# Attention products in full fp32 in place of three rounded passes

## The diff under test

The four kinds of product and their counterparts in the setup for the class row are each one matmul on fp32 operands. ScalarE's copies write fp32 tiles; VectorE's splits of xT, g, v, pT and of the constant operands are gone, and TensorE waits for ScalarE's copy instead. A semaphore is added for the class column of xT. The experts, the dispatch and the combination keep `mm3`.

```diff
-        qk_hi = keep("qk_hi", [P, C, D], f32r)
-        qk_lo = keep("qk_lo", [P, C, D], f32r)
-        wvT_hi = keep("wvT_hi", [P, C, D], f32r)
-        wvT_lo = keep("wvT_lo", [P, C, D], f32r)
+        qk = keep("qk", [P, C, D])
+        wvT = keep("wvT", [P, C, D])
...
+            def mm(o, w, x, first, last):
+                return nc.tensor.matmul(o, w, x, start=first, stop=last)
...
             def attn_g(g, b):
                 n, k = g * G + b, b % 2
-                pe.wait_ge(xT_split, n + 1)
+                pe.wait_ge(xT_copied, n + 1)
                 for c2 in range(C):
                     for c in range(C):
-                        m = mm3(bank(2)[:, c2 * NQ:(c2 + 1) * NQ], qk_hi[:, c, c2 * P:(c2 + 1) * P],
-                                qk_lo[:, c, c2 * P:(c2 + 1) * P], xT_hi[:, k, c, 0:NQ], xT_lo[:, k, c, 0:NQ],
-                                c == 0, c == C - 1)
+                        m = mm(bank(2)[:, c2 * NQ:(c2 + 1) * NQ], qk[:, c, c2 * P:(c2 + 1) * P], xT[:, k, c, 0:NQ],
+                               c == 0, c == C - 1)
                 m.then_inc(g_ready, 1)
...
             def attn_out(g, b):
                 n, k = g * G + b, b % 2
-                pe.wait_ge(pT_split, n + 1)
-                pe.wait_ge(v_split, n + 1)
+                pe.wait_ge(pT_copied, n + 1)
+                pe.wait_ge(v_copied, n + 1)
...
-            def attn_front(g, b):
-                n, k = g * G + b, b % 2
-                dve.wait_ge(xT_rounded, n + 1)
-                lo(xT_lo[:, k, :, 0:NQ], bank(k).rearrange("p (c n) -> p c n", c=C), xT_hi[:, k, :, 0:NQ])\
-                    .then_inc(xT_split, 1)
-
-            def attn_g(g, b):
-                dve.wait_ge(g_rounded, g * G + b + 1)
-                STT(g_lo[:, :, :], bank(2).rearrange("p (c n) -> p c n", c=C), SCALE, f(g_hi[:, :, :]),
-                    ALU.mult, ALU.subtract).then_inc(g_split, 1)
-
-            def attn_v(g, b):
-                k = b % 2
-                dve.wait_ge(v_rounded, g * G + b + 1)
-                lo(v_lo[:, k, :, :], bank(3).rearrange("p (r n) -> p r n", r=R), v_hi[:, k, :, :])\
-                    .then_inc(v_split, 1)
...
-            def attn_pT(g, b):
-                dve.wait_ge(pT_rounded, g * G + b + 1)
-                lo(pT_lo[:, :, :], bank(6).rearrange("p (r n) -> p r n", r=R), pT_hi[:, :, :]).then_inc(pT_split, 1)
```

More of the change, by code:

```diff
@@ L88, in vit_tower @@
         hcls_b = keep("hcls_b", [P, D])
-        xcls_hi = keep("xcls_hi", [P, C, 2], f32r)
-        xcls_lo = keep("xcls_lo", [P, C, 2], f32r)
+        xcls = keep("xcls", [P, C, 2])
         ycls3 = keep("ycls3", [3, D], f32r)
@@ L148, in vit_tower @@
         wq_n, wk_n, wv_n, sn_n, b1_n, sgam, gg, clsrow, junk, ssq, snorm, srin, cst, cmv, cve, csq, csc, \
-            xc, xc_hi, xc_lo, gc_hi, gc_lo, cf, yc, yc_hi, yc_lo, y3, cmax, cnegm, csumc, cexpT = phase(
+            xc, xcT, gcT, cf, yc, yc_hi, yc_lo, y3, cmax, cnegm, csumc, cexpT = phase(
                 ("wq_n", [P, C, D], f32), ("wk_n", [P, C, D], f32), ("wv_n", [P, C, D], f32),
@@ L155, in vit_tower @@
                 ("csq", [P, 4], f32), ("csc", [P, 8], f32),
-                ("xc", [P, D], f32), ("xc_hi", [P, C, P], f32r), ("xc_lo", [P, C, P], f32r),
-                ("gc_hi", [P, C, P], f32r), ("gc_lo", [P, C, P], f32r), ("cf", [P, 4], f32),
+                ("xc", [P, D], f32), ("xcT", [P, C, P], f32), ("gcT", [P, C, P], f32), ("cf", [P, 4], f32),
                 ("yc", [P, D], f32), ("yc_hi", [P, C, P], f32r), ("yc_lo", [P, C, P], f32r),
@@ L160, in vit_tower @@
                 ("csumc", [P, 1], f32), ("cexpT", [P, E], f32))
[L161 to L166, removed]
+        xhat, xT, gT, masked, sm, _, v, prob, pT, base = phase(
+            ("xhat", [P, 2, R, D], f32), ("xT", [P, 2, C, NT], f32), ("gT", [P, C, NQ], f32),
+            ("masked", [P, R, NT], f32), ("sm", [P, R, NT], f32), ("first_lsb", [P, 488], f32),
+            ("v", [P, 2, R, D], f32), ("prob", [P, 2, R, NT], f32),
+            ("pT", [P, R, NQ], f32), ("base", [P, R, D], f32))
         y, yT_hi, yT_lo, lsb, dT, y_hi, y_lo, d_hi, d3 = phase(
@@ L228, in vit_tower @@
         xT_ready = sem("xT_ready")
-        xT_rounded = sem("xT_rounded")
-        xT_split = sem("xT_split")
+        xT_copied = sem("xT_copied")
         g_ready = sem("g_ready")
-        g_rounded = sem("g_rounded")
-        g_split = sem("g_split")
+        g_copied = sem("g_copied")
         v_ready = sem("v_ready")
-        v_rounded = sem("v_rounded")
-        v_split = sem("v_split")
+        v_copied = sem("v_copied")
+        xcls_copied = sem("xcls_copied")
         scores_ready = sem("scores_ready")
@@ L244, in vit_tower @@
         pT_ready = sem("pT_ready")
-        pT_rounded = sem("pT_rounded")
-        pT_split = sem("pT_split")
+        pT_copied = sem("pT_copied")
         attn_ready = sem("attn_ready")
@@ L536, in _ @@
             for c in range(C):
-                mm3(bank(1)[:, 0:D], xc_hi[:, c, :], xc_lo[:, c, :], wvT_hi[:, c, :], wvT_lo[:, c, :],
-                    c == 0, c == C - 1)
+                mm(bank(1)[:, 0:D], xcT[:, c, :], wvT[:, c, :], c == 0, c == C - 1)
             for c2 in range(C):
                 for c in range(C):
-                    m = mm3(bank(2)[:, c2 * P:(c2 + 1) * P], qk_hi[:, c, c2 * P:(c2 + 1) * P],
-                            qk_lo[:, c, c2 * P:(c2 + 1) * P], xc_hi[:, c, :], xc_lo[:, c, :],
-                            c == 0, c == C - 1)
+                    m = mm(bank(2)[:, c2 * P:(c2 + 1) * P], qk[:, c, c2 * P:(c2 + 1) * P], xcT[:, c, :],
+                           c == 0, c == C - 1)
             m.then_inc(pe_setup, 1)
@@ L547, in _ @@
             for c in range(C):
-                m = mm3(bank(3)[:, 0:P], gc_hi[:, c, :], gc_lo[:, c, :], xc_hi[:, c, :], xc_lo[:, c, :],
-                        c == 0, c == C - 1)
+                m = mm(bank(3)[:, 0:P], gcT[:, c, :], xcT[:, c, :], c == 0, c == C - 1)
             m.then_inc(pe_setup, 1)
@@ L579, in attn_xT @@
                 if b >= 2:
-                    pe.wait_ge(xT_split, n - 1)
+                    pe.wait_ge(xT_copied, n - 1)
                 for r in range(R):
@@ L599, in attn_v @@
                 if b >= 1:
-                    pe.wait_ge(v_split, n)
+                    pe.wait_ge(v_copied, n)
                 for r in range(R):
                     for c in range(C):
-                        m = mm3(bank(3)[:, r * D:(r + 1) * D], xT_hi[:, k, c, r * P:(r + 1) * P],
-                                xT_lo[:, k, c, r * P:(r + 1) * P], wvT_hi[:, c, :], wvT_lo[:, c, :],
-                                c == 0, c == C - 1)
+                        m = mm(bank(3)[:, r * D:(r + 1) * D], xT[:, k, c, r * P:(r + 1) * P], wvT[:, c, :],
+                               c == 0, c == C - 1)
                 m.then_inc(v_ready, 1)
@@ L609, in attn_scores @@
                 n, k = g * G + b, b % 2
-                pe.wait_ge(g_split, n + 1)
+                pe.wait_ge(g_copied, n + 1)
+                pe.wait_ge(xcls_copied, n + 1)
                 if b >= 1:
@@ L614, in attn_scores @@
                     for c in range(C):
-                        m = mm3(bank(4 + r)[:, 0:NT], g_hi[:, c, r * P:(r + 1) * P],
-                                g_lo[:, c, r * P:(r + 1) * P], xT_hi[:, k, c, :], xT_lo[:, k, c, :],
-                                c == 0, c == C - 1)
+                        m = mm(bank(4 + r)[:, 0:NT], gT[:, c, r * P:(r + 1) * P], xT[:, k, c, :],
+                               c == 0, c == C - 1)
                 m.then_inc(scores_ready, 1)
@@ L636, in attn_out @@
                     for r2 in range(R):
-                        m = mm3(bank(7)[:, r * D:(r + 1) * D], pT_hi[:, r2, r * P:(r + 1) * P],
-                                pT_lo[:, r2, r * P:(r + 1) * P], v_hi[:, k, r2, :], v_lo[:, k, r2, :],
-                                r2 == 0, r2 == R - 1)
+                        m = mm(bank(7)[:, r * D:(r + 1) * D], pT[:, r2, r * P:(r + 1) * P], v[:, k, r2, :],
+                               r2 == 0, r2 == R - 1)
                 m.then_inc(attn_ready, 1)
@@ L904, in _ @@
             act.wait_ge(pe_setup, 1)
-            copy(qk_hi[:, :, :], bank(0).rearrange("p (c n) -> p c n", c=C)).then_inc(act_setup, 1)
-            copy(wvT_hi[:, :, :], bank(1).rearrange("p (c n) -> p c n", c=C)).then_inc(act_setup, 1)
+            copy(qk[:, :, :], bank(0).rearrange("p (c n) -> p c n", c=C)).then_inc(act_setup, 1)
+            copy(wvT[:, :, :], bank(1).rearrange("p (c n) -> p c n", c=C)).then_inc(act_setup, 1)
             act.wait_ge(pe_setup, 2)
@@ L912, in _ @@
             copy(b1T[:, :], bank(0)[:, D:D + E * J])
-            copy(xc_hi[:, :, :], bank(0)[:, 0:D].rearrange("p (c n) -> p c n", c=C)).then_inc(act_setup, 1)
+            copy(xcT[:, :, :], bank(0)[:, 0:D].rearrange("p (c n) -> p c n", c=C)).then_inc(act_setup, 1)
             pe_gray_start(1)
@@ L916, in _ @@
             copy(vcls_b[:, :], bank(1)[:, 0:D]).then_inc(act_setup, 1)
```

(42 more changed lines are left out.)

## The computation

```python
q = jnp.einsum('bse,ke->bsk', x, WQ)
k = jnp.einsum('bse,ke->bsk', x, WK)
v = jnp.einsum('bse,ve->bsv', x, WV)
scores = jnp.einsum('bsk,btk->bst', q, k) * SCALE
masked = jnp.where(jnp.tril(scores) == 0, -jnp.inf, scores)
attn = jax.nn.softmax(masked, axis=-1)
return jnp.einsum('bst,btv->bsv', attn, v)
...
h = h + _L0_attn_ref(_layernorm(h, axis=-1), L0_attn_WQ, L0_attn_WK, L0_attn_WV)
h = h + _L0_ffn_ref(_layernorm(h, axis=-1), ...)
```

## Where the time went without the edit

| what | value |
|---|---|
| time, median of three runs | 1483.21 us |
| span of the profiled execution | 1478.4 us |
| mean granted TensorE clock | 0.971 |
| TensorE busy (matmul) | 1366.3 us, 92% |
| VectorE busy | 1009.5 us, 68% |
| ScalarE busy | 845.7 us, 57% |
| chain that ended last, by engine | PE 81%, DVE 9%, ACT 5%, issue 4% |
| TensorE (matmul) idle until a low part was made: input xT, probabilities pT, g, v | 14.7, 5.6, 0.5, 0 us |

### Profiler output for the unedited kernel

The page is one execution under the profiler, slowest core; times in us unless marked ns, Lnnn a source line. Parts: engine busy times, 40 slices in busy tenths (PEclk is TensorE's granted clock), DMA queues, the critical chain, the costliest instruction groups (busy, mean ns, idle before and its releaser), DMA issues.

```text
span 1478.4 us, 26255 instructions
## 1 busy us (share of the span) xinstructions
PE 1366.3 (92%) x8399; PEld 1173.8 (79%) x8399; DVE 1009.5 (68%) x2081; ACT 845.7 (57%) x1692; POOL 352.7 (24%) x283
## 2 busy tenths in 40 slices
PE   5877999999988999999998798999999899999998
PEld 4776768888887667888897666888889766888888
DVE  6777867777847775778775787777785787444434
ACT  3146766556525776555643686655653587656552
POOL 0000024444201003444300002444410101444430
PEclk9889989999999898999999999999999999999999
DMA  4000014343100003343400001434310001333310
GB/s 147 22 1 1 1 44 142 121 129 115 48 31 1 1 12 114 112 133 105 123 8 24 1 1 53 145 108 131 114 47 30 1 1 37 100 96 99 92 47 29
DMA packets 90261, 94.90 MB, mean 64 GB/s; under 512 B 6788, under 2 KB 81976, under 8 KB 90168
## 3 DMA queue, kind: packets, MB, share of 16 engines
q1 hardware_dynamic: 90168, 93.77, 20.4%
HBM read 85.90 MB, written 4.21 MB: 61 GB/s over the span
## 4 chain that ended last, share of the span: by engine, by line
PE 81%; DVE 9%; ACT 5%; issue 4%; SPq 1%; DMA 1%; DVEq 0%; ACTq 0%
PE ps L482 25%; PE ps L484 23%; PE ps L483 23%; PE ps L487 7%; PE ps L501 2%; PE ps L712 1%; ACT dT L1039 1%; DVE tmx L1548 1%; DVE d_lo L1227 1%; DVE xT_lo L1227 1%; ACT d_hi L869 1%; DVE tneg L1552 0%; DVE yT_lo L1227 0%; DVE tdl L1553 0%; DMA sgam<-ffn_slot_norm_gamma_dram 0%
## 5 line engine op out<-in xcount | busy, mean ns | idle before, releaser
L482 PE MATMUL ps<-w_hi,hT_lo 128*128 128x256 f32 x1024 | 291.5, 285 | 0.6
L484 PE MATMUL ps<-w_hi,hT_hi 128*128 128x256 f32 x1024 | 289.5, 283 | 0.0
L483 PE MATMUL ps<-w_lo,hT_hi 128*128 128x256 f32 x1024 | 289.2, 282 | 0.0
L446 POOL TENSOR_TENSOR w_lo<-w_in,w_hi 128x512 fp32r<-128x512 f32 x128 | 165.2, 1292 | 483.3 <-ACT w_hi L869 483.3
L1069 ACT ACTIVATE ps<-ps,b1T 128x512 f32<-128x512 f32 x256 | 167.9, 656 | 130.8 <-PE ps L484 130.8
L1227 DVE TENSOR_TENSOR hT_lo<-ps,hT_hi 128x512 fp32r<-128x512 f32 x256 | 173.7, 686 | 82.3 <-ACT hT_hi L869 71.6
L451 POOL TENSOR_TENSOR w_lo<-w_in,w_hi 128x512 fp32r<-128x512 f32 x128 | 165.8, 1295 | 250.4 <-DVE w_hi L1603 250.4
L482 PEld LDWEIGHTS ps<-w_hi,hT_lo 128*128 128x128 f32 x1024 | 194.5, 190 | 22.8 <-DVE eo_f L1610 10.8
L482 PE MATMUL ps<-slot_hi,w_lo 128*128 (+1 forms) x512 | 206.3, 403 | 4.6 <-ACT d L869 3.3
L483 PE MATMUL ps<-slot_lo,w_hi 128*128 (+1 forms) x512 | 203.8, 398 | 0.0
L484 PE MATMUL ps<-slot_hi,w_hi 128*128 (+1 forms) x512 | 203.2, 397 | 0.0
(11 more groups left out here) (289 smaller groups left out, 2920.4 us busy)
## 6 DMA issues: line engine op xcount, KB each, us to landing
w_in<-in_L_ffn_w_dram SPq DMA_DIRECT2D x256, 256.0 KB, 2.9
xrow<-in_x_dram SPq DMA_DIRECT2D x14, 768.0 KB, 5.0
b_b<-in_L_ffn_b_dram SPq DMA_DIRECT2D x32, 128.0 KB, 3.1
out_dram<-hres SPq DMA_DIRECT2D x16, 256.0 KB, 2.3
gray<-gray SPq DMA_DIRECT2D x28, 112.0 KB, 2.2
x_p<-in_x_dram SPq DMA_DIRECT2D x2, 768.0 KB, 4.8
sn_n<-n_L_ffn_slot_embeds_dram SPq DMA_DIRECT2D x1, 1024.0 KB, 9.8
gray<-gray SPq DMA_DIRECT2D x28, 15.0 KB, 2.1
```

What stands on the lines that cost most here:

```text
L446: nc.gpsimd.tensor_tensor(w1_lo[:, q, :, :], w1_in[:, q % 2, :, :], w1_hi[:, q, :, :].bitcast(f32), ALU.subtract).then_inc(w1_split, 1)
L482: nc.tensor.matmul(o, w_lo, x_hi, start=first, stop=False, skip_group_check=shared)
L483: nc.tensor.matmul(o, w_hi, x_lo, start=False, stop=False, skip_group_check=shared)
L484: return nc.tensor.matmul(o, w_hi, x_hi, start=False, stop=last, skip_group_check=shared)
```

## Timing with the edit

New time over old: 1.0079, so slower.

The changed kernel takes 1493.43 us, the median of 12 runs (1487.27 to 1498.38), beside 1479.68 us before (12 runs, 1472.47 to 1485.7): ratio 1.0079, 95% interval [1.0057, 1.0102], 8 to 15 us slower (12 us by the ratio, 14 by the two medians). A second set of runs gave 1.0083 [1.0049, 1.0116].

A forecast was written before the change was run, and what follows sets the result against it. The prediction took TensorE (92% busy) to bound the kernel, with VectorE nearly full too in the attention. Its two counts, +3 us and +2.5 us, gave 1486 us, in a range of 1472 to 1500 us.

The forecast's parts named there:

- The price of a product: Attention on TensorE: each of 256 fp32 products costs 0.417 us, 0.066 us more than three rounded passes, 17 us in all.
- What the splits' removal gives back: TensorE idle time ended by VectorE's splits: 14.7, 5.6 and 0.5 us, 20.8 us, of which about 14 us goes.
- the sum: Whole kernel: 17 us of longer attention products against about 14 us of removed waits, +3 us.
- The count by periods: Attention per image: 7.6 us of TensorE against a 7.01 us period, 8 us more, 5.5 us back at group ends: +2.5 us.

## Looking back

### Why the prediction was right about the range and short on the size

The forecast was 1486 us (1472 to 1500), "within 1%" with 0.78. The time fell inside the range and the change was within 1% by both ratios (1.0079 and 1.0083), though both intervals reach past 1%. The forecast had 3 us of loss, and 12 were measured: about half of them in the attention, where it was looked for, and the rest outside it, for which the forecast had no term.

**The main cause.** One fp32 product costs TensorE more than the three rounded passes that it replaces, 0.432 us against 0.357 us, and in the attention TensorE is the bound: it was busy 95.18 of 101.7 us there before and is busy 107.19 of 107.2 us after, so the attention became 5.5 us longer. The removal of the splits cannot pay for the products, because the longer products had already used most of the idle time that the splits caused. Removed alone, with three passes kept, the splits are worth 8.8 us of the attention and 10.7 us of the whole (1471.41 us against 1482.14 us). With fp32 products on both sides, removing them shortens the attention by 4.0 us (111.2 to 107.2 us), and the whole time by nothing that can be told (ratio to before 1.0073 with the splits, 1.0079 and 1.0083 without). Where no splits are in the way on either side, the products lengthen the attention by 14.3 us (92.9 to 107.2 us).

**Where the rest lies.** Behind the attention's windows lie 32 of the 256 products, the output of each group's last two images, in the time of the dispatch; otherwise the two kernels do the same work there. In the two profiled executions after the change, of 1496.5 and 1488.6 us, against 1478.4 us before, the attention is 5.5 and 5.2 us longer, the dispatch 6.7 and 3.5 us, the experts and the combination 4.4 and 3.9 us, and the setup 1.5 us longer and 2.4 us shorter. What of that goes with TensorE's granted clock is told below.

**The price of a product was a little low.** I took 0.417 us from nine convolution products of the setup, and 0.066 us more than three passes; the attention's own rows give 0.432 us and 0.075 us more, 19 us in place of 17. Where no splits are in the way, 14.3 us of it show in the attention's windows, which hold 224 of the 256 products; the first products of the first three groups run at the lower clock, where fp32 costs nothing more (last section). The Trainium skill, "FP8 and Floating Point Precision", has true fp32 as four passes through the array; the trace comes near that, with 0.432 us against 0.119 us for one rounded matmul of the same 256 columns (3.6 times).

**What the splits' removal gives back was read too high: the step that failed.** I counted 20.8 us of TensorE's idle time as ended by splits and gave 14 us of it back. The row of the tile view for the split input (14.7 us, 11 waits) held more than the split: the view of all waits of the kernel before (microseconds in all, times, longest) has 6.5 us in 9 waits for it:

```profile
PE ps L482 <- issue: 18.3, 7, 4.4
...
PE ps L482 <- DVE xT_lo L1227: 6.5, 9, 0.9
...
PE ps L482 <- DVE pT_lo L1227: 5.6, 4, 1.4
```

The other two waits, 8.2 us, are the idle times at the head of a group, which this view puts under "issue": the third group's products began at 790.60 us after 4.4 us of idling, 3.9 us after the split had ended. They stay after the change:

```profile
PE ps L479 <- issue: 7.0, 2, 3.7
...
PE ps L479 <- ACT pT L858: 2.7, 4, 0.7
```

So at most 12.6 us were there to be won, not 20.8, and of the 5.6 us for the probabilities 2.7 us stayed as a wait for ScalarE's copy. Then the sum took the two halves as if each met the kernel before. An idle time can be filled by longer work or be removed, not both: in the attention the products alone added 9.5 us (101.7 to 111.2), less than their extra work, since idle time fell from 6.5 to 2.2 us, and only those 2.2 us and some shorter spacing behind them were left for the second half. Where the sum had 17 - 14 = 3 us, the attention had 9.5 - 4.0 = 5.5 us. Both terms were too large, and it is luck that their errors nearly cancel.

**The count by periods had the right price and the wrong count.** It took 7.6 us of TensorE for an image against 7.01 us from one masking to the next, 8 us more over about 13 such periods, and gave 5.5 us back at the ends of the groups. The second and the third interval of each group did become 7.80 and 7.36 us, 7.6 in the mean. But the first fell from 7.2 us and more to 5.6 us, since TensorE has only 12 products between those two maskings, not 16 (802.78 to 808.42 us in the third group). From the first to the last masking the third group took 20.80 us in place of 21.16: less, not more. Before, a masking waited for what VectorE had ahead of it, splits among it: the last one began 1.88 us after the scores were done (816.42 us), after the change 0.20 us (823.58 us). On TensorE, from the first product of g to the end of the last scores, that group took 27.79 us in place of 25.82. The +8 us and the -5.5 us were thus both wrong, and that the count came to 2.5 us is no support for it.

**The clock was in no term.** TensorE ran at 0.5 of its full clock (1.2 in place of 2.4 GHz) in some stretches behind waits. In the third group after the change it idled for 0.69, 2.21 and 0.98 us, and the logits behind that began at the lower level, 0.42 us from one matmul's start to the next in place of 0.23; before, it idled there for 1.41, 2.35 and 1.06 us and fell too. Further on in that dispatch the two executions part: the granted clock of the whole dispatch was 0.91 after and 0.96 before, and it took 98.1 us against 93.6 us. The mean granted clock was 0.9663 in 43 runs of the kernel before and 0.9635 in 20 runs of the changed one: 0.0028 of 1485 us, about 8 us more at the lower level and at most 4 us of work lost. I did not allow for it. Runs at the same granted clock tell the two apart. Mean times before and after:

| mean granted clock of the run | before | after | difference |
|---|---|---|---|
| 0.959 to 0.961 | 1490.7 us (3 runs) | 1496.6 us (7) | 5.9 us |
| 0.962 to 0.964 | 1486.4 us (11) | 1493.7 us (6) | 7.2 us |
| 0.965 to 0.967 | 1482.1 us (13) | 1490.1 us (3) | 8.1 us |
| 0.968 and 0.969 | 1478.9 us (10) | 1488.4 us (4) | 9.4 us |

At the same clock the changed kernel is 6 to 9 us slower; over all these runs the means differ by 10.8 us. A straight line of time over clock through all 63 runs gives 8 us at the same clock and leaves 3 us that go with the lower clock (an estimate). So the larger part of the loss is there at the same clock. The Trainium skill, "TensorE: Matmul & The Clock Gate", Part 1, has the clock set by how busy TensorE has been lately, half when idle; the trace agrees in that idle times precede the fall.

**What stays open.** The attention (5.5 us; in the third group the logits began 8.1 us after the last product of the scores in place of 8.4, so about 1 us of it is won again) and the clock (about 3 us) make 7 to 8 of the 12 us; the interval of the total is 8 to 15 us, so the rest may be none. But with extra matmuls in the dispatch's waits, which lifted the granted clock to 0.98 or more there, the two kernels took 1478.25 and 1475.36 us, equal within 0.4% or 6 us, though the attention still differed by 3.8 us. That pair gives the clock a larger share than the runs at the same clock do. In the profiles of that pair the setup, which the extra matmuls do not touch, was 5.7 us shorter in the changed kernel (its first product of g began at 83.9 us against 89.6 us), which alone would hide the attention's difference in those two executions; the changed kernel's own setup took 87.9 and 84.0 us in its two executions, so much of that is chance. Why the extra matmuls close the whole gap is not settled, nor why the clock should be lower without the splits.

### What to carry to other kernels

When a change both lengthens an engine's work and removes waits of the same engine, do not add the two: ask which idle time the longer work would fill by itself, and count only what is left as won. Read a wait from the view that names what ended it and check one instance in the timeline, since a row of one tile can hold a wait that another thing ended. Where waits sit close together, look at the granted clock behind them before and after, for a few microseconds at the lower level can weigh about as much as the change itself.

### What the runs showed that was not expected

A tiny VectorE instruction became almost seven times as long. The scaling of the row maxima (128x2 numbers) took 0.17 us in all 16 cases before; after the change its median is 1.11 us (tile view: shortest, median, longest in ns):

```profile
L1420 DVE TENSOR_SCALAR negm<-mx x16: 168/1112/1199, 96.7 to 1175.6; 128x2 f32<-128x2 f32 x16
```

It is long in 12 of the 16 cases. The three of the third group lie beside GpSimd's addition of the edges, and both end together (timelines of VectorE and GpSimd, after; one of the three):

```profile
818.60 1.12 DVE L1420 TENSOR_SCALAR negm<-mx 128x2 f32<-128x2 f32 x1
```

```profile
818.42 1.27 POOL L451 TENSOR_TENSOR base<-base,edge 128x512 f32<-128x512 f32 x1 [6.46 <-ACT base L858]
```

Before, the addition had ended 0.19 us and more before the scaling began (806.32 and 806.51 us in that group's second image). It is the splits that kept the two apart: with fp32 products and the splits kept all 16 cases took 0.17 us, and with three passes and no splits the median was 1.12 us. The Trainium skill, "SBUF — State Buffer", section on the two separate sides, has VectorE, for some kinds of its instructions, and GpSimd share a pair of ports that one holds for its whole instruction while the other is blocked. The trace fits that, with 1.12 us in place of 0.17; which kind this instruction is no run here shows. In the attention it costs nothing measurable here, as TensorE never waits there.

The second thing: at the lower clock an fp32 product and three rounded passes cost nearly the same. The first four products of the third group's attention took 798.39 - 795.79 = 2.60 us after the change, 0.65 us each, where three rounded matmuls there started 0.21 us apart, 0.64 us in all (timeline of TensorE, before):

```profile
791.13 0.41 PE L484 MATMUL ps<-xT_hi,qk_hi 128*128 128x256 f32 x1
791.34 0.41 PE L482 MATMUL ps<-xT_hi,qk_lo 128*128 128x256 f32 x1
```

The change's extra cost on TensorE thus shows only at the full clock.
